# Batch 1's attention sums copied by ScalarE and inverted by GpSimd's power -1

## The edit

For batch 1 of each attention, ScalarE copies the sums out of PSUM into `den` in two halves of 256 tokens; GpSimd raises each half to the power -1 into `rden`; VectorE waits for a half and multiplies. Batch 0 stays as it was. On GpSimd the two powers stand between the two powers -1/2 of the norm behind the attention.

```diff
@@ ScalarE, the end of attention(a)
+                act.wait_ge(s.den_psum, B * a + 2)
+                for c in range(0, S, BANK // 2):
+                    n = slice(c, c + BANK // 2)
+                    nc.scalar.activation(den[:, n], sums_at(1)[:, n], ACT.Copy).then_inc(s.den_ready, 1)
@@ GpSimd
+            own.go(nc.gpsimd.memset(minus_one[:], -1.0))
...
+            def invert_sums(a):
+
+                for c in range(2):
+                    n = slice(c * BANK // 2, (c + 1) * BANK // 2)
+                    pool.wait_ge(s.den_ready, 2 * a + c + 1)
+                    nc.gpsimd.tensor_tensor(rden[:, n], den[:, n], bc(minus_one[:], [P, BANK // 2]),
+                                            ALU.pow).then_inc(s.rden_ready, 1)
+                    pool.wait_ge(s.rden_ready, 2 * a + c + 1)
...
-            rstd_of()
+            rstd_of((0,))
+            invert_sums(0)
+            rstd_of((1,))
...
@@ VectorE, divide(b)
-                    dve.wait_ge(s.den_psum, B * a + b + 1)
+                    if b == 0:
+                        dve.wait_ge(s.den_psum, B * a + b + 1)
                     for c in range(0, S, chunk):
                         n = slice(c, c + chunk)
-                        own.do(V.reciprocal(rden[:, n], sums_at(b)[:, n]))
+                        if b == 0:
+                            own.do(V.reciprocal(rden[:, n], sums_at(b)[:, n]))
+                        else:
+                            dve.wait_ge(s.rden_ready, 2 * a + c // chunk + 1)
                         if c == 0:
                             dve.wait_ge(s.od_psum, ROUNDS[a] + (b + 1) * len(PIECES[a]))
                         V.tensor_tensor(oT[:, b * S + c:b * S + c + chunk], values_at(b)[:, n], rden[:, n],
```

More of the change, by code:

```diff
@@ L136 @@
     "den_psum": "TensorE: a block's sums of weights", "od_psum": "TensorE: a round's weighted values",
+    "den_ready": "ScalarE: 256 tokens' sums of batch 1 are out of PSUM", "rden_ready": "GpSimd: their power -1",
     "o_ready": "DVE: 256 tokens' values divided by the sums, out of PSUM",
@@ L227, in build @@
         rden = sb("rden", [P, S])
+        den = sb("den", [P, S])
+        minus_one = sb("minus_one", [P, 1])
         oT = sb("oT", [P, TOK])
@@ L1092, in _ @@
             split_maxima(1)
-            rstd_of()
+            rstd_of((0,))
+            invert_sums(1)
+            rstd_of((1,))
             rstd_of()
             split_maxima(2)
-            rstd_of()
+            rstd_of((0,))
+            invert_sums(2)
+            rstd_of((1,))
         @block.vector
```

## What the kernel has to compute

```python
def _L3_xattn_ref(x1, x2, wq, wk, wv, wo, bo):
    ...
    dots = jnp.einsum('bhnd,bhmd->bhnm', q, k) * SCALE
    attn = jax.nn.softmax(dots, axis=-1)
    out = jnp.einsum('bhnm,bhmd->bhnd', attn, v)
    out = out.transpose(0, 2, 1, 3).reshape(b, n, DIM)
    return out @ wo.T + bo
...
x = x + _L0_xattn_ref(_layernorm(x, axis=-1), ctx_1024, ...)
...
x = x + _L2_xattn_ref(_layernorm(x, axis=-1), ctx_1024, ctx_1024, mask_BxSxS2_bf0, ...)
...
x = x + _L3_xattn_ref(_layernorm(x, axis=-1), ctx_1024, ...)
```

## The kernel as it stood

| | before |
|---|---|
| time, median of 3 runs | 458.0 us (454.68 to 461.6) |
| the profiled execution's time, span | 455.84 us, 454.1 us |
| busy: PE, DVE, ACT, POOL | 315.1, 329.9, 173.3, 66.3 us |
| reciprocals of the sums, L1229 DVE | x12, 21.0 us, 1752 ns each |
| products, L1232 DVE | x12, 424 ns each |
| copies of 128x512 out of PSUM, L826 ACT | x6, 592 ns each |
| power -1/2 of 128x4, L1000 POOL | x22, 22.3 us, 1014 ns each |
| shares of the chain that ended last, by line | rden L1229 2%, rstd L1000 1%, oT L1232 0% |

### One profiled run, no edit

The page is one execution under the profiler, slowest core; times in us unless marked ns, Lnnn a source line. Parts: engine busy times, 40 slices in busy tenths (PEclk is TensorE's granted clock), DMA queues, the critical chain, the costliest instruction groups (busy, mean ns, idle before and its releaser), DMA issues. The chain is left out here.

```text
span 454.1 us, 4966 instructions
## 1 busy us (share of the span) xinstructions
PE 315.1 (69%) x1833; PEld 143.8 (32%) x1836; DVE 329.9 (73%) x827; ACT 173.3 (38%) x162; POOL 66.3 (15%) x96
## 2 busy tenths in 40 slices
PE   3789789569676566566547679998780087689385
PEld 3532358454440010100114433233330054223042
DVE  7689673959779989899588776057488865905975
ACT  3106133014317979887346311431248201054000
POOL 4229541440050000000000002001000001110000
PEclk9989989859986989968658699998886568999769
DMA  8300000000000000000000000000000000000001
GB/s 301 137 1 1 0 2 0 1 1 0 0 1 1 1 1 0 1 1 0 0 0 1 1 0 1 1 1 1 1 0 0 0 0 1 0 1 1 1 0 46
DMA packets 3222, 5.79 MB, mean 13 GB/s; under 512 B 174, under 2 KB 2427, under 8 KB 3195
## 3 DMA queue, kind: packets, MB, share of 16 engines
q1 hardware_dynamic: 3198, 5.48, 3.3%
HBM read 4.96 MB, written 0.52 MB: 12 GB/s over the span
## 5 line engine op out<-in xcount | busy, mean ns | idle before, releaser
L677 PE MATMUL ps<-wide,wpad 128*32 128x512 f32 x308 | 52.1, 735 | 31.5 <-ACT wide L903 31.3
L1000 POOL TENSOR_TENSOR rstd<-veps,minus_half 128x4 f32<-128x4 f32 x22 | 22.3, 1014 | 325.2 <-DVE veps L1113 325.2
L903 ACT ACTIVATE wide<-wide 128x2048 f32<-128x2048 f32 (+1 forms) x27 | 48.8, 1837 | 10.7 <-DVE wide L1468 10.0
L1468 DVE TENSOR_SCALAR wide<-qT,textT 128x512 f32<-128x512 f32 x104 | 42.8, 479 | 1.1 <-ACT wide L903 0.7
L1229 DVE RECIPROCAL rden<-ps 128x256 f32<-128x256 f32 x12 | 21.0, 1752 | 30.6 <-PE ps L485 30.6
L390 PE MATMUL ps<-ones_bf 128*128 128x512 bf16 x143 | 42.7, 448 | 0.0
L835 ACT ACTIVATE eT<-ps 103x2048 f32<-103x2048 f32 (+2 forms) x16 | 30.0, 1876 | 26.8 <-PE ps L470 26.8
L818 ACT ACTIVATE yT<-ps 128x512 f32<-128x512 f32 x12 | 7.2, 597 | 83.4 <-PE ps L398 83.4
L677 PEld LDWEIGHTS ps<-wide,wpad 128*32 128x32 f32 x308 | 6.9, 118 | 75.0 <-ACT wide L903 74.6
L398 PE MATMUL ps<-blob,y 128*128 128x128 f32 x80 | 15.9, 340 | 19.7 <-DVE y L1130 18.7
L1223 DVE TENSOR_REDUCE smax<-ps 128x16 f32<-128x1232 f32 (+1 forms) x24 | 28.2, 1223 | 1.7 <-PE ps L436 1.2
(11 more groups left out here) (268 smaller groups left out, 599.8 us busy)
## 6 DMA issues: line engine op xcount, KB each, us to landing
blob<-blob_dram SPq DMA_DIRECT2D x2, 896.0 KB, 8.9
blob<-blob_dram SPq DMA_DIRECT2D x1, 647.0 KB, 4.2
blob<-blob_dram SPq DMA_DIRECT2D x1, 640.0 KB, 5.4
blob<-blob_dram SPq DMA_DIRECT2D x1, 580.0 KB, 6.4
x_sb<-x_dram SPq DMA_DIRECT2D x1, 512.0 KB, 3.7
out_dram<-x_sb SPq DMA_DIRECT2D x2, 256.0 KB, 2.3
blob<-blob_dram SPq DMA_DIRECT2D x1, 492.0 KB, 4.4
maskT_words<-mask_dram SPq DMA_DIRECT2D x1, 77.0 KB
```

Source lines behind the costliest of these rows:

```text
L677: ins = nc.tensor.matmul(ps[32 * j:32 * j + 32, 5 + b, :], wpad[:, ROWS - 1 - i:ROWS - 1 - i + 32], hid[g % 2][:, j, :], start=(i == 0), s ...
L903: nc.scalar.activation(hid[g % 2][:, 0:k, :], pre[g % 3][:, 0:k, :], ACT.Tanh).then_inc(s.tanh_ready, 1)
L1000: nc.gpsimd.tensor_tensor(rstd[:, h], veps[:, h], minus_half[:, h], ALU.pow).then_inc(s.rstd_ready, 1)
L1468: ins = V.tensor_scalar(pre[g % 3][:, j, :], featT[:, b * S:(b + 1) * S], textT[:, b * SK + t:b * SK + t + 1], None, ALU.add)
```

## Expected

The prediction took VectorE's division of batch 1 to bound the kernel where the change acts. With 16 us per GpSimd power, the three attentions add 27, 28 and 21 us: 458 + 76 = 534 us, range 462 to 745 us.

## Timing with the edit

Run time went up by 50.9%.

The kernel takes 686.15 us (median of 4 runs, 682.71 to 687.72) against 457.41 us of the kernel before (4 runs); the ratio is 1.509, with a 95% interval from 1.501 to 1.517. The profiled execution's span is 684.7 us, where it was 454.1.

A forecast was written before the change was run, and what follows sets the result against it.

The forecast's parts named there:

- What bounds the stage: In batch 1's division, VectorE's reciprocals and products bound the kernel; the projection waits for the last product; gain at most 10.5 us.
- The price of the power: One GpSimd power of 128x256 takes 1.6 us if all fixed, 50 to 65 us if all growing; 16 us expected.
- a quarter of 65, d = 16 us: Estimated time of one GpSimd power of 128x256: mostly growth with columns, softened because four columns hardly fill a pipeline.
- The sum over the three stages: Attentions 0, 1 and 2 lose 27, 28 and 21 us, with 8 us hidden in attention 2; together +76 us.
- The way to the other side: GpSimd's power is nearly all fixed cost, 1.6 us; the three stages give back 2.0, 0.2 and 3.5 us; kernel 452 us.

## Review

### Why the direction was right and the size was wrong

The kernel takes 1.51 times as long as before, 686.15 us, where 534 us were forecast. The main cause is the arithmetic of GpSimd's power itself. One power -1 of 128x256 takes 41.12 us where VectorE's reciprocal of the same tile took 1.75 us, and in each attention two of them stand one behind the other between batch 1's sums and its last product. With a plain product in the power's place (0.61 us; it leaves out the inversion), and every copy, wait and place in the order of work kept, the kernel took 450.66 us against 458.39 before, instead of 686.15.

**What bounds the stage: right.** The prediction said that the projection of the second 256 tokens waits for batch 1's last product, and that the gain could not pass six reciprocals, 10.5 us. VectorE waited 237.7 us for the powers before its six products, and the chain that ended last runs through them in attention 2. With the product in the power's place the kernel took 1.35% less than the kernel before (0.9 to 1.9%), some 6 us, inside that bound. The copies on ScalarE were put at 0.4 us each and took 0.38.

**The price of the power: wrong, the step that failed.** Before, four columns cost 1.01 us, and the prediction gave the right bounds: 1.6 us for 256 columns if all of the cost is fixed, 50 to 65 us if all of it grows. It then took "a quarter of 65, d = 16 us", on the thought that four columns hardly fill a pipeline. Nothing in the profile showed such filling, and the runs speak against it: a power of 128 columns took 20.73 us, so a column costs 0.159 us between 4 and 128 columns and 0.159 us again between 128 and 256, with 0.3 to 0.4 us fixed. The prediction also had in hand that nearly 0.8 us of the power of four columns was its own arithmetic, beyond a plain product's cost. Spread over four columns, this gives 0.2 us a column and 51 us, an overestimate by a quarter, since only 4 x 0.159 = 0.64 us of it grows with the columns; 16 us was too low by a factor of 2.6. That single term was mis-sized: the forecast loss was 76 us and the measured one 229. The range reached up to 745 us, which is the sum with d near 51 us; so the growth in full was seen as possible, and the fault lay in the unsupported discount.

**The sum over the three stages: right.** With d the price of one power of 256 columns, its terms were 2d - 5.3 us in attention 0, 2d - 3.5 in attention 1, and 2d - 11.4 in attention 2, where batch 0's rounding on VectorE hides 8 us. With d = 41.12 they give 76.9, 78.7 and 70.8 us, 226.5 in all, and 458 + 226.5 = 684.5 us; the trace shows 77.1, 79.0 and 71.1 us, and the measured time is 686.15. With half of the columns by the power and the other half by a product, 21.3 us in place of each d (20.73 and 0.40 us and the gaps between), the kernel took 566.5 us and the same sum gives 565.6.

**The way to the other side: not met.** A power with a nearly fixed cost would have given 452 us; a kernel with a cheap instruction in that place did reach 450.66, so only the price stood between this change and a small gain.

**What else could have made the power slow: not these.** Storing the exponent in 256 columns, not repeating one, left it at 41.24 us. Raising ones, not the sums, left it at 41.12 us. Nor did VectorE's work beside it: the six powers lie between 41.117 and 41.132 us, though VectorE was nearly idle beside those of attentions 0 and 1 and busy for the first 8 us of those of attention 2.

The Trainium skill, in GPSIMD Engine Reference, section 4.1, sends elementwise additions, products and maxima to VectorE and puts GpSimd at about half its speed for operations with two inputs. The products of 128x256 in these traces give a factor of 1.4 (0.61 us on GpSimd with one column repeated, 0.42 us on VectorE with one operand in PSUM), somewhat less than two. For the inversion the measured factor is 23 (41.12 to 1.75 us), so the page's factor can't be carried over from products to the power.

### What to carry to other kernels

The cost of GpSimd's power at four columns was no measure of its cost at 256: where two sizes of the same operation aren't in the profile, take what exceeds a plain operation of the same engine as growing with the columns, and keep any discount that no row shows out of the likeliest case. Here that gives 51 us against 41 measured, where the discount gave 16. GpSimd's power is fit for a few columns (1.01 us for 128x4, a norm's 1/sqrt) and not for whole tiles. Moving work off the busiest engine helps only if its new price is below what it replaces or fits the time that is hidden there: here two reciprocals, 3.5 us, and at most 8 us hidden in one of the three attentions, against 82 us of powers.

### What the runs showed of the hardware

GpSimd's cost per column depends on the operation by two orders of magnitude: the plain product grows by (612 - 400) / 128 = 1.7 ns per column, the power by 159 ns. The same power of ones and of the sums took 41124 ns in the mean.

During the long waits TensorE's granted clock was low. These are the stretches of the three stages before, then after (us; busy us of PE, PEld, DVE, ACT and POOL; granted clock; DMA), and then that from the last product to the end, before and after:

```profile
50.75:57.54 6.79, 3.16 (x21) 1.06 (x13) 5.63 (x8) 0.00 (x0) 1.02 (x1) 1.00 0.00 0
305.78:313.35 7.57, 5.93 (x43) 1.79 (x42) 6.06 (x9) 1.88 (x1) 1.01 (x1) 1.00 0.01 2
419.50:433.85 14.35, 5.31 (x34) 1.85 (x26) 12.80 (x21) 0.79 (x1) 1.01 (x1) 0.74 0.00 1
```

```profile
50.48:134.36 83.88, 3.62 (x21) 1.47 (x13) 2.21 (x6) 0.66 (x2) 83.27 (x3) 0.53 0.00 0
384.16:470.71 86.55, 6.45 (x44) 2.20 (x42) 2.65 (x7) 2.54 (x3) 83.25 (x3) 0.55 0.00 0
577.36:662.78 85.42, 5.31 (x34) 1.85 (x26) 9.66 (x19) 1.45 (x3) 83.26 (x3) 0.54 0.00 0
```

```profile
433.85:454.10 20.25, 14.29 (x66) 8.07 (x66) 12.01 (x30) 1.19 (x2) 1.01 (x1) 0.84 0.08 26
```

```profile
662.78:684.70 21.92, 14.64 (x66) 8.80 (x66) 12.02 (x30) 1.19 (x2) 1.01 (x1) 0.73 0.08 24
```

While TensorE stood nearly idle (busy for 3.6 to 6.5 us of each 84 to 87) the grant was 0.53 to 0.55, close to 0.5, its 1.2 GHz level. The end took 21.9 us against 20.3 at a mean grant of 0.73 against 0.84: of the matmuls of the last projection, a pair took 0.74 us after and 0.44 before, as the timelines show. On the chain that ended last, the transposes and matmuls of this projection take 3.9 us after and 2.2 before, which is all of the difference.

```profile
680.42 0.74 PE L812 MATMUL ps<-w3T,yT 128*128 128x128 f32 x2
```

```profile
450.10 0.44 PE L809 MATMUL ps<-w3T,yT 128*128 128x128 f32 x2
```

That is 1.7 of the 3.5 us that the span grew outside the three stages. It is read from the two traces, and that the long waits caused it isn't shown. In the trace with the product in the power's place, which has no long wait, the pairs of the same projection took 0.44, 0.54, 0.74 and 0.74 us.
